# Order of the units behind the sort: fourth shared block, group-2 transposes and gather pieces in an adapter-and-experts kernel

**Profile.** One profiled execution on the slowest core, in us unless ns is written; L12 is line 12 of the kernel. 1 busy time (PEld: TensorE's weight loads), 2 busy tenths in 40 slices (PEclk: granted clock), 3 DMA queues, 4 the chain that ended last, 5 costly groups with the idle time before them and its releaser, 6 DMA issues.

```text
span 180.0 us, 4968 instructions
## 1 busy us (share of the span) xinstructions
PE 159.4 (89%) x1615; PEld 143.9 (80%) x1615; DVE 137.8 (77%) x350; ACT 114.2 (63%) x281; POOL 85.8 (48%) x139
## 2 busy tenths in 40 slices
PE   0597799999999999989999999698999759999980
PEld 0376599999999999979989988586998657999980
DVE  0444999997368999989999999997689704784685
ACT  3336766646478769779795545849598614977530
POOL 6080000000399986797379968732117400772570
PEclk9999999999999999999999999999999988999997
DMA  5899396999400000000000001117001194134254
GB/s 121 275 342 314 100 308 188 315 306 349 143 7 13 15 15 18 13 5 18 18 4 7 18 8 46 32 45 220 1 4 44 46 275 138 44 102 121 68 166 135
DMA packets 26824, 19.83 MB, mean 110 GB/s; under 512 B 4712, under 2 KB 23536, under 8 KB 26800
## 3 DMA queue, kind: packets, MB, share of 16 engines
q1 hardware_dynamic: 25616, 17.38, 32.6%
q0 software_dynamic: 896, 1.84, 3.6%
q10 hardware_dynamic: 288, 0.30, 0.9%
HBM read 13.28 MB, written 5.64 MB: 105 GB/s over the span
## 4 chain that ended last, share of the span: by engine, by line
PE 30%; DVE 21%; issue 14%; POOL 14%; DMA 12%; SPq 4%; ACT 2%; POOLq 1%; DVEq 0%; ACTq 0%
PE ps_out L464 7%; POOL routed L1287 7%; POOL sorted_scratch L1278 6%; DVE a L904 6%; DMA region<-in_L_cond_skill_down 3%; DVE a_sb L898 3%; PE ps_up L450 3%; DMA sorted_scratch<-norm,slot_u 3%; PE ps_up L451 3%; PE ps_up L452 3%; PE ps_gate L450 2%; PE ps_gate L451 2%; PE ps_gate L452 2%; DVE w L868 2%; SPq L347 2%
## 5 line engine op out<-in xcount | busy, mean ns | idle before, releaser
L720 ACT ACTIVATE g_sb<-ps_gate 128x512 f32<-128x512 f32 x48 | 28.4, 592 | 23.4 <-PE ps_gate L452 21.8
L450 PE MATMUL ps_gate<-x,w 128*128 128x256 f16 x96 | 26.4, 275 | 2.5 <-DVE x L874 1.4
L898 DVE SCALAR_TENSOR_TENSOR a_sb<-g_sb,mix_w,ps_up 128x512 f32<-128x512 f32 x32 | 23.8, 745 | 6.1 <-PE ps_up L452 2.8
L450 PE MATMUL ps_up<-x,w 128*128 128x256 f16 x96 | 26.5, 276 | 1.5 <-DVE a L898 1.4
L452 PE MATMUL ps_up<-x,w 128*128 128x256 f16 x96 | 26.5, 276 | 0.0
L451 PE MATMUL ps_up<-x,w 128*128 128x256 f16 x96 | 26.5, 276 | 0.0
L452 PE MATMUL ps_gate<-x,w 128*128 128x256 f16 x96 | 26.5, 276 | 0.0
L451 PE MATMUL ps_gate<-x,w 128*128 128x256 f16 x96 | 26.5, 276 | 0.0
L868 DVE SCALAR_TENSOR_TENSOR w<-region,w 128x512 f16<-128x512 f32 x26 | 17.4, 682 | 9.1 <-ACT w L704 5.7
L726 ACT ACTIVATE a<-a_sb 128x512 f16<-128x512 f32 x32 | 20.0, 624 | 6.8 <-DVE a_sb L898 6.5
L480 PE MATMUL ps_out<-w,a 128*128 x128 | 23.4, 219 | 1.0 <-issue 0.8
(11 more groups left out here) (148 smaller groups left out, 398.4 us busy)
## 6 DMA issues: line engine op xcount, KB each, us to landing
region<-in_L_cond_skill_gate SPq DMA_DIRECT2D x8, 256.0 KB, 3.9
region<-in_L_cond_skill_up SPq DMA_DIRECT2D x8, 256.0 KB, 4.4
region<-in_L_cond_skill_down SPq DMA_DIRECT2D x8, 256.0 KB, 5.0
x_tok<-in_x SPq DMA_DIRECT2D x4, 256.0 KB, 6.7
f_raw<-in_L_ffn_expert_w SPq DMA_DIRECT2D x1, 1024.0 KB, 10.3
routed_scratch<-w SPq DMA_DIRECT2D x4, 256.0 KB, 3.8
sorted_scratch<-zeros SPq DMA_DIRECT2D x1, 960.0 KB, 9.6
sorted_scratch<-zeros SPq DMA_DIRECT2D x1, 832.0 KB, 10.2
```

What stands on the lines that cost most here:

```text
L450: pe.matmul(dst, w16[:, w_cols(e, 0, col)], x16[:, 0, xs], start=True, stop=False)
L720: act.activation(g_sb[:, Q % 2, :], ps_gate[Q % 2][:, :], ACT.Gelu_apprx_tanh, scale=1.0 / WS).then_inc(gelu_done, 1)
L898: dve.scalar_tensor_tensor(out=dst, in0=g_sb[:, Q % 2, :], scalar=weight, in1=ps_up[Q % 2][:, :], op0=ALU.mult, op1=ALU.mult).then_inc(pro ...
```

**Starting point.**

| what | value |
|---|---|
| median of 3 runs | 182.66 us (180.62 to 182.95) |
| the profiled execution's own time | 181.71 us |
| its span in the profile | 180.0 us |
| TensorE busy | 159.4 us (89%) |
| VectorE busy | 137.8 us (77%) |
| ScalarE busy | 114.2 us (63%) |
| GpSimd busy | 85.8 us (48%) |
| mean granted TensorE clock | 0.984 |
| granted clock from 146.0 to 150.6 us | 0.63 |
| VectorE, last dense unit added (4 instructions, from 175.91 us) | 1.25 us |
| VectorE, last two tiles of `finish` (from 177.19 us) | 0.62 us |

**Reference program.**

```python
# x: 8 sequences x 256 tokens x 128 features, cond_8: (8, 8)
def _L0_cond_ref(x, router_logits, ...):        # top 2 of 8 skills per sequence, and a shared one
    out = sum over the 2 chosen e of w[b, e] * _gemma_mlp(x, skill_gate[e], skill_up[e], skill_down[e])
    return out + _gemma_mlp(x, shared_gate, shared_up, shared_down)      # 128 -> 512 -> 128, gelu(g) * u

def _L0_ffn_ref(x, ...):                        # LayerNorm, then ternary weights
    h = (x - mu) / jnp.sqrt(var + LN_EPS) * ln_gamma + ln_beta
    shared_out = jax.nn.silu(h @ sw1.T) @ sw2.T                          # 128 -> 256 -> 128
    probs = jax.nn.softmax(h @ router_w.T, axis=-1)
    top_prob, top_idx = jnp.max(probs, axis=-1), jnp.argmax(probs, axis=-1)   # top 1 of 8 per token
    routed_out = top_prob * expert[top_idx](h)                           # 128 -> 256 -> 128, silu
    return shared_out + routed_out

out = x + _L0_ffn_ref(_L0_cond_ref(x, cond_8, ...), ...)
```

**Change tried.**

`UNITS` is reordered: the fourth shared block goes from ahead of group 2's four units of tiles to behind them. The transposes of group 2's first two units are taken out of the regular place (two units ahead) and stand together behind the third block's second layer, which in turn is issued ahead of the next unit's first layer; ScalarE's copies and VectorE's splits follow the same order. The second block's first layer is issued ahead of the transposes of group 1's first unit instead of behind them. The tiles of group 2 are gathered and added in three pieces of two tiles instead of one of four and one of two, and the last three pieces are added after the last dense unit.

```diff
-    FEATURES_AT = [(2, 0), (2, 5), (3, 5)]
-    LOGITS_AT = [(2, 1), (2, 6), (3, 6)]
+    FEATURES_AT = [(2, 0), (2, 5), (3, 6)]
+    LOGITS_AT = [(2, 1), (2, 6), (3, 7)]
...
-    PIECES = [(0, 0, 2), (0, 2, 4), (0, 4, 6), (0, 6, 8), (1, 8, 12), (1, 12, 14)]
+    PIECES = [(0, 0, 2), (0, 2, 4), (0, 4, 6), (0, 6, 8), (1, 8, 10), (1, 10, 12), (1, 12, 14)]
...
-    UNITS = ([("shared", 0), ("shared", 1)] + [("tiles", j) for j in range(4)] + [("shared", 2), ("shared", 3)]
-             + [("tiles", j) for j in range(4, 8)] + [("dense", d) for d in range(NE // 2)])
+    UNITS = ([("shared", 0), ("shared", 1)] + [("tiles", j) for j in range(4)] + [("shared", 2)]
+             + [("tiles", j) for j in range(4, 8)] + [("shared", 3)] + [("dense", d) for d in range(NE // 2)])
...
-            store(4, 2, out_ready, 5)
             store(B - 1, 1, y_taken, len(UNITS))
-            store(B - 2, 1, out_ready, 6)
+            store(4, 2, out_ready, 6)
+            store(B - 2, 1, out_ready, 7)
...
+            first_layer(1)
             sorted_T(0)
-            first_layer(1)
             down(NQ - 1, experts[NQ - 1])
...
-                if u + 2 in TU:
+                if u + 2 in TU[:4] + TU[6:]:
                     sorted_T(TU.index(u + 2))
-                second_layer(u - 1)
-                if u == TU[3] + 2:
+                if u != TU[4]:
+                    second_layer(u - 1)
+                if u == TU[4] - 1:
+                    second_layer(u)
                     experts_of(1)
+                    sorted_T(4)
+                    sorted_T(5)
...
-                if u + 2 in TU:
+                if u == TU[4] - 1:
+                    sorted_features(4)
+                    sorted_features(5)
+                elif u + 2 in TU[:4] + TU[6:]:
                     sorted_features(TU.index(u + 2))
...
-                if u + 2 in SPLITS:
+                if u + 2 in SPLITS and u + 2 not in TU[4:6]:
                     split(u + 2)
...
                 take(u)
+                if u == TU[4] - 1:
+                    split(TU[4])
+                    split(TU[5])
                 if kind == "dense" and at < 2:
                     finish(2 * at)
                     finish(2 * at + 1)
-                elif kind == "dense":
-                    finish(at + 2)
+            for k in range(4, len(PIECES)):
+                finish(k)
```

**Outcome.** Faster: a run takes 0.84% less time than it did.

The changed kernel took 180.20 us (median of 42 runs, 179.64 to 181.64) beside 182.48 us of the kernel before (42 runs, 180.23 to 184.57). The ratio is 0.9916 with a 95% interval of 0.9899 to 0.9934: 1.5 us faster (1.2 to 1.8). Medians here are over all executions, and differ by 2.3 us, while ratios leave out executions more than 1.5% above the fastest of their kernel, which are 26 of the 69 of the kernel before timed beside the experiments and none of the changed kernel's, so a ratio need not be the quotient of two medians.

The account below looks back on a forecast made before the run. TensorE was taken to carry the path from about 123 us; its net -3.4 us put the end at 171.4 + 1.2 + 1.9 + 2.5 = 177.0 against 180.0 us. Forecast 179.7 us, 8 times in 10 between 177.4 and 182.0 us.

Parts of the forecast that it names:

- The 2.91 us wait for the load is filled by two second layers, 4.2 us less: TensorE before group 2's first transposes: group 1's last second layer (2.45 us) and the third block's (1.95) fill the idle wait.
- A new wait of about 1.7 us for ScalarE's copy and VectorE's split: Behind group 2's two back-to-back transposes: nothing covers copy (0.79 us) and split (second half 0.69), so TensorE idles about 1.7 us.
- About 1 us given back while TensorE waits for activations in the next two units: In the two units after group 2's back-to-back transposes: TensorE waits for activations, a loss of about 1 us.
- About 1.1 us saved, because the fourth block's first layer runs at full clock: Fourth block, kept for later: its first layer escapes the low clock (0.63 for 4.6 us), about 1.1 us saved.
- The second block's first layer moves into an earlier wait, 0.8 us: Ahead of group 2's scatter: two stretches of 0.43 us leave the chain; scatter, load and all behind come some 0.8 us sooner.
- Group 1's gathers start some 3 us sooner and group 2's some 5 us: GpSimd's gathers at the end: the last one, which ended the chain at 177.16 us, lands near 172 us.
- The end: gathers off the chain, dense product and three pieces behind it, 5.6 us after the last matmul: Kernel's end: VectorE's dense product (1.25 us), three pieces of 0.62 us, then the store: 171.4 + 1.2 + 1.9 + 2.5 = 177.0 us.
- The sum for TensorE: TensorE's net: -0.8 - 4.2 - 1.1 + 2.7 = -3.4 us; its last matmul ends at 171.4 instead of 174.8 us.
- The way to slower: Idle around the back-to-back transposes draws the low clock over four routed units, doubling about 9 us of matmuls: 187 us; slower 0.04.

**Why the prediction was right in its direction and too large in its gain.**

The prediction was 179.7 us, a gain of 3.0 us. Measured were 180.20 us and, by the ratio of 0.9916 (0.9899 to 0.9934), a gain of 1.5 us; by the medians of all executions it is 2.3 us. The time lies in the range of 177.4 to 182.0 us; the gain is between half and three quarters of the forecast.

The parts of the change have these names below. Reordered units: the fourth shared block behind group 2's tiles, and the transposes of group 2's first two units together behind the third block's second layer. Swap: the second block's first layer ahead of group 1's first transposes. Features' place: the third block's transposes to features, and its logits, one step later in the adapter stage. Smaller pieces: group 2 added in three pieces of two tiles behind the last dense unit, instead of the old pieces of four and two behind the third and fourth dense unit.

**The main cause.** The gain comes from the reordered units: put alone into the kernel before, they took 180.48 us beside 182.48 (0.989, 0.984 to 0.994), and the changed kernel without the swap kept the whole gain (0.989, 0.982 to 0.996). What they do first is to take the gathers off the end: group 1's last second layer no longer stands behind the load of group 2, the last gather is issued at 171.85 us with the reordered units alone and at 174.18 us before, and the chain then ends with TensorE and VectorE.

What they do second is to make a fall of the clock cheaper. From the third block's first layer to its last matmul TensorE took, in one profile of each kernel:

| order of units | clock stayed full behind the wait | clock fell |
|---|---|---|
| old | 31.63 us (with the swap alone) | 32.78 us (the kernel before), 32.92 us (features' place alone) |
| new | 31.75 us (swap undone), 31.76 us (features' place undone), 31.81 us (with 7 idle matmuls) | 32.21 us (the changed kernel), 32.32 us (old pieces), 32.34 us (reordered units alone) |

So by these nine profiles the new order gives TensorE nothing with the full clock, and some 0.5 us with the low one: a fall costs it about 1.2 us in the old order, where TensorE is the only full compute engine, and 0.5 us in the new one, where it mostly waits for ScalarE anyhow. The times go the same way: with a mean clock of 0.999 or more the kernels differ by 0.5 us (180.61 and 180.14), at 0.983 or less by 2.5 us (182.83 and 180.32). That the clock makes all of these 2.5 us is not shown. Two findings speak against it: one execution of the old order whose clock stayed full still took 181.49 us, and with 12 unused matmuls in the old wait three executions at the full clock took 181.88 to 183.11 us.

**The 2.91 us wait for the load is filled by two second layers, 4.2 us less.** Right. The two layers took 2.24 and 1.78 us (start to next start) behind the load, 4.0 us, and now stand ahead of the transposes.

**A new wait of about 1.7 us for ScalarE's copy and VectorE's split.** The size is right, 1.72 us. The reason holds for the changed kernel's profile, but with the swap undone, with the old pieces and with the features' place undone TensorE waited 1.45, 1.20 and 1.57 us for the load of the second unit, beside nearly full or full DMA engines (share 0.79 to 1.05 from 146 to 148 us), while the first unit's copy ran. A faster copy or split would not have shortened that part.

**About 1 us given back while TensorE waits for activations in the next two units.** This is the step that failed for TensorE. From the first layer of group 2's first unit (147.71 us) to that of its third (153.92 us) pass 6.2 us. Before, the same work and the fourth block's second layer (1.79 us) took 152.40 to 158.21 us, so the work itself is 4.0 us: 2.2 us were given back, not 1. With the clock held full by seven unused matmuls it is 153.67 - 148.16 = 5.5 us, and with the swap undone, where the clock stayed full by itself, 153.65 - 148.08 = 5.6 us. So 1.5 us are waits for ScalarE, which works through six to eight activations per unit almost without a gap, and 0.7 us the clock. Both units' transposes, copies and splits stand in a row, so nothing covers ScalarE until the second layer of the first unit starts.

**About 1.1 us saved, because the fourth block's first layer runs at full clock.** Too large: it fell from 1.62 us (148.67 to 150.29) to 0.87 us, 0.75 us less. The low clock itself didn't go away; it moved to the next layers.

**The second block's first layer moves into an earlier wait, 0.8 us.** Nearly the right size for the wrong reason, so luck. The changed kernel is 1.04 us ahead at the third block (140.97 and 142.01 us). But the swap alone left that start at 142.11 us and the time at 0.998 (0.993 to 1.003), as the layer has to wait for ScalarE's activations until 123.19 us. What did most of it was a line that the prediction passed over: the transposes of the third block's features one step later in the adapter stage. Alone they brought the start to 141.31 us, since TensorE no longer waits 1.46 us for ScalarE's normalisation, though no gain in time was measured (1.002, 0.998 to 1.007); taken out of the changed kernel they cost 1.0 us (181.16 instead of 180.20).

**Group 1's gathers start some 3 us sooner and group 2's some 5 us.** Both too large. The first of group 1 is issued 1.25 us sooner (151.39 instead of 152.64), the first of group 2 3.69 us (164.25 instead of 167.94), and the last 3.6 us. The second layer ahead of group 1's gathers did start 4.6 us sooner, but SyncE issues the stores of its results only behind the loads of group 2, and those came 1.04 us sooner; the gathers wait for the stores. It cost nothing here, as the gathers had left the end of the chain all the same.

**The end: gathers off the chain, dense product and three pieces behind it, 5.6 us after the last matmul.** Right: 178.6 - 173.18 = 5.4 us. What wasn't drawn from this sum is that the smaller pieces cost time. With the old pieces the changed kernel took 179.61 us, some 0.6 us less, as the adds for four tiles start before TensorE ends and only two tiles are left behind the dense product.

**The sum for TensorE** was -3.4 us and came to -1.6 us (174.79 to 173.18 us): -1.04 us ahead of the third block, and -0.57 us behind it, where the forecast had -2.6. The activations of the two units are 1.2 us of the miss and the fourth block's layer 0.35; some 0.3 us no run accounts for.

**The way to slower**, the low clock over all four routed units and 187 us, did not come: the clock was low from about 149 to 153 us, mostly beside a busy ScalarE.

In parts, by medians from different chips and so rough: reordered units -2.0 us, features' place about -0.9 (179.61 against 180.48, with the swap), smaller pieces +0.6. The parts don't simply add: put into the kernel before, neither the swap nor the features' place gave a ratio clear of 1.

**What to carry to other kernels.**

When two units' transposes are put back to back, cost the engine that both pass through next in full, and not only the latency of the first. A low-clock stretch is dear where TensorE is the only full engine (1.2 us here) and cheap where it would mostly wait anyhow (0.5 us), so look at all engines in the stretch of the low clock, and at the times over many executions sorted by their clock, since one profile shows one of them. To say how much sooner a gather or load starts, follow its store through the issuing engine's list as well: here work that was done 4.6 us sooner let its gathers start only 1.25 us sooner. Take a change of many parts apart by runs: here one part brought most, one small line about 1 us, one nothing that the runs could show, and one took 0.6 us back.

**What the runs showed of the hardware.**

- A matmul of 128x128 in 32-bit floats, at full clock, took 0.223 us: 16 of them show as 32 records over 3.57 us (146.71 to 150.28 us). A transpose of the same shape and type by TensorE takes half, some 0.11 us. The Trainium skill, "FP8 and Floating Point Precision", TensorE Precision Notes, tells of 4 passes through the array for a true 32-bit matmul; the trace agrees, as 0.223 us is four times the 0.056 us at which the adapter's matmuls of 128 columns in 16-bit floats follow each other.
- With full DMA engines (share 1.03) the clock held at 1.00 as long as TensorE had matmuls, and fell behind a wait of 1.72 us at a share of 0.94, though not in the first layer that followed. One wait of 2.91 us was followed by a fall within the first second layer, and another of 3.09 us, in the kernel with the swap alone, by no fall at all (stretch 146 to 150 us at 1.00). Of the changed kernel's 44 executions 16 had a mean clock of 0.988 or less; with seven idle matmuls in the wait none of 12 had. So a wait makes a fall more likely, but doesn't decide it.
- The landing of the last indirect scatter, from its start, took 2.38 to 2.41 us in six of the seven profiled executions whose chain up to group 2's load has it, and 4.32 us in the seventh. The Trainium skill, "DMA: Bandwidth & Descriptors", Anatomy of one DMA, puts the fixed part of a transfer at about 2.0 us, most of it the receipt of the write; the usual 2.41 us agrees with the total, its parts no run here shows, and the 4.32 us shows how far one can stray.
